# Token sums and column sums of squares on GpSimd, low halves on VectorE, from the output projection on

### What is the reference?

```python
x = x + attn(layernorm(x))      # x: (16, 2048, 1024) float32, 4 heads of 256
x = x + ffn(layernorm(x))

# attn: q, k, v = x @ Wq.T, x @ Wk.T, x @ Wv.T
#   causal softmax(q k^T) v, without a scale
#   sq = elu(q) + 1;  A_mem = (sq @ mem) / (sq @ z + 1e-6);  g = sigmoid(betas)
#   out = (g * A_mem + (1 - g) * softmax_part) @ Wo.T + bo
# ffn (eight groups, m = 4096 tokens each; no activation between the layers):
#   h2 = (x @ W1.T + b1) @ W2.T + b2
```

### What was edited?

Operands of the token generations 2 and 3 (read by the two units W) and 4 and 5 (read by the units F) change hands. VectorE now forms their low halves, but for operands 0 and 1 of generation 2, which GpSimd forms inside attention as before. GpSimd now forms the sums t1 to t4 of these generations, and the column sums of squares s2 beside the column sums s1 that it had. Generations 0 and 1 (Q, K, V) keep the split of before. The arithmetic is the same. The semaphores are renamed (d_t1 to t_sum1, p_op to lo_op, d_s2 to p_s2), and two waits are added: before t2 on all t4 of the generation before, and before t4 on t2 of the same generation, since the engine may have changed.

```diff
--- before.py
+++ after.py
...
@@ -964,10 +964,10 @@
                 wait_final(e, u, ei)
                 if ei >= 3:
                     pr = ei - 3
-                    e.wait_ge(d_s2, 14 * w + (1 if pr == 0 else 4 if pr == 4
+                    e.wait_ge(p_s2, 14 * w + (1 if pr == 0 else 4 if pr == 4
                                               else acc_no(pr)))
                 elif m >= 3:
-                    e.wait_ge(d_s2, 14 * w)
+                    e.wait_ge(p_s2, 14 * w)
                 if ei == 0:
                     e.wait_ge(d_ev, 64 * (u // 10 + 1))
                 e.activation(sqr[m % 3][:],
...
@@ -1287,11 +1287,16 @@
                 e.reciprocal(rt[:], rt[:]).then_inc(d_rs, 1)
         if s < hi:
             for gi, c in sums(s, -1, 0):
-                vector_t12(e, gi, c)
+                if gi % 6 < 2:
+                    token_t12(e, gi, c)
             for gi, c in sums(s, 1, 2):
-                vector_t34(e, gi, c)
+                if gi % 6 < 2:
+                    token_t34(e, gi, c)
             for gi, c in norms(s):
                 vector_norm(e, gi, c)
+            for gi, k, c in convs(s):
+                if gi % 6 >= 2:
+                    low_half(e, gi, k, c)
         for u, ei in finals(s, 1, lo, hi):
             if kind(u) == "Q":
                 n = 16 * qkv_no(u) + ei
@@ -1316,24 +1321,6 @@
                 e.scalar_tensor_tensor(el[m % 5][:], cf[n % 5][:], 0.0,
                                        el[m % 5][:], op0=OP.max, op1=OP.add
                                        ).then_inc(d_sq, 1)
-        for u, ei in finals(s, 2, lo, hi):
-            if kind(u) == "W" and ei not in (0, 4):
-                w = 2 * (u // 10) + u % 2
-                m = 16 * w + ei
-                th = out_at(ei)[1]
-                e.wait_ge(a_sq, m + 1)
-                if ei == 1:
-                    if w > 0:
-                        e.wait_ge(pe_cs, 4 * w)
-                    e.wait_ge(pe_xt, 32 * (u // 10 + 1))
-                if ei in (1, 5):
-                    e.tensor_tensor(s2[th][:], sqr[(m - 1) % 3][:], sqr[m % 3][:],
-                                    op=OP.add).then_inc(d_s2, 1)
-                else:
-                    pr = 3 if ei == 8 else 6 if ei == 12 else acc_no(ei) - 1
-                    e.wait_ge(d_s2, 14 * w + pr)
-                    e.tensor_tensor(s2[th][:], s2[th][:], sqr[m % 3][:], op=OP.add
-                                    ).then_inc(d_s2, 1)
         if s >= hi or s < 0:
             return
         u, r = s // SLOTS, s % SLOTS
...
@@ -1408,11 +1395,11 @@
             e.tensor_tensor(out, pb[4 + p][:], cu[p][:], op=OP.add
                             ).then_inc(d_c12, 1)
 
-    def vector_t12(e, gi, c):
+    def token_t12(e, gi, c):
         g = src_of(gi)
-        e.wait_ge(p_op[gi % 2], conv_no(gi, 0, c))
+        e.wait_ge(lo_op[gi % 2], conv_no(gi, 0, c))
         e.tensor_tensor(g[c][:, 0:512], g[c][:, 512:1024], g[c][:, 0:512],
-                        op=OP.subtract).then_inc(d_t1, 1)
+                        op=OP.subtract).then_inc(t_sum1, 1)
         if gi % 6 in (2, 3):
             e.wait_ge(ld_g[4 + c], 16 * (load_no(gi) + 1))
         else:
@@ -1421,18 +1408,21 @@
             e.wait_ge(pe_mt, 16 * (gi // 6 + 1))
             e.wait_ge(p_sub, NT * (gi // 6 + 1))
         elif gi > 0:
-            e.wait_ge(p_op[(gi - 1) % 2], conv_no(gi - 1, 2, 3))
-        e.wait_ge(d_t1, 4 * gi + c + 1)
+            e.wait_ge(lo_op[(gi - 1) % 2], conv_no(gi - 1, 2, 3))
+        e.wait_ge(t_sum1, 4 * gi + c + 1)
+        if gi > 0:
+            e.wait_ge(t_sum4, 4 * gi)
         e.tensor_tensor(t2b[c][:], g[4 + c][:, 512:1024], g[c][:, 0:512],
-                        op=OP.subtract).then_inc(d_t2, 1)
-
-    def vector_t34(e, gi, c):
+                        op=OP.subtract).then_inc(t_sum2, 1)
+
+    def token_t34(e, gi, c):
         g = src_of(gi)
-        e.wait_ge(p_op[gi % 2], conv_no(gi, 1, c))
+        e.wait_ge(lo_op[gi % 2], conv_no(gi, 1, c))
+        e.wait_ge(t_sum2, 4 * gi + c + 1)
         e.tensor_tensor(g[4 + c][:, 0:512], g[4 + c][:, 0:512], t2b[c][:],
-                        op=OP.subtract).then_inc(d_t4, 1)
+                        op=OP.subtract).then_inc(t_sum4, 1)
         e.tensor_tensor(g[c][:, 512:1024], g[4 + c][:, 512:1024],
-                        g[c][:, 512:1024], op=OP.subtract).then_inc(d_t3, 1)
+                        g[c][:, 512:1024], op=OP.subtract).then_inc(t_sum3, 1)
 
     def vector_norm(e, gi, c):
         g = src_of(gi)
...
@@ -1668,7 +1658,7 @@
 
         w = 2 * (u // 10) + u % 10 - 7
         e.wait_ge(p_s1, 14 * (w + 1))
-        e.wait_ge(d_s2, 14 * (w + 1))
+        e.wait_ge(p_s2, 14 * (w + 1))
         for v, acc in enumerate((s1[h], s2[h])):
             e.wait_ge(d_c11, 4 * u + 2 * h + v + 1)
             e.matmul(pb[4 + 2 * h + v][:], oned[:, 0:1].to_broadcast([128, 128]),
@@ -1840,16 +1830,23 @@
         else:
             e.tensor_tensor(a12, a12, a11, op=OP.subtract).then_inc(p_fsum, 1)
 
-    def gpsimd_conv(e, gi, k, c):
+    def low_half(e, gi, k, c):
         o = opnd(gi, k)
         e.wait_ge(a_op[gi % 2], conv_no(gi, k, c))
         e.tensor_tensor(lo_of(o, c), quarter(gi, k, c), hi_of(o, c),
-                        op=OP.subtract).then_inc(p_op[gi % 2], 1)
+                        op=OP.subtract).then_inc(lo_op[gi % 2], 1)
 
     def gpsimd_slot(e, s, lo, hi):
         if s < hi:
+            for gi, c in sums(s, -1, 0):
+                if gi % 6 >= 2:
+                    token_t12(e, gi, c)
+            for gi, c in sums(s, 1, 2):
+                if gi % 6 >= 2:
+                    token_t34(e, gi, c)
             for gi, k, c in convs(s):
-                gpsimd_conv(e, gi, k, c)
+                if gi % 6 < 2:
+                    low_half(e, gi, k, c)
             u, r = s // SLOTS, s % SLOTS
             if s >= 0 and kind(u) == "V" and r == 0:
                 b, blk = u // 10, half_no(u) % 2
@@ -1898,6 +1895,24 @@
                     e.wait_ge(p_s1, 14 * w + pr)
                     e.tensor_tensor(s1[th][:], s1[th][:], x1, op=OP.add
                                     ).then_inc(p_s1, 1)
+        for u, ei in finals(s, 2, lo, hi):
+            if kind(u) == "W" and ei not in (0, 4):
+                w = 2 * (u // 10) + u % 2
+                m = 16 * w + ei
+                th = out_at(ei)[1]
+                e.wait_ge(a_sq, m + 1)
+                if ei == 1:
+                    if w > 0:
+                        e.wait_ge(pe_cs, 4 * w)
+                    e.wait_ge(pe_xt, 32 * (u // 10 + 1))
+                if ei in (1, 5):
+                    e.tensor_tensor(s2[th][:], sqr[(m - 1) % 3][:], sqr[m % 3][:],
+                                    op=OP.add).then_inc(p_s2, 1)
+                else:
+                    pr = 3 if ei == 8 else 6 if ei == 12 else acc_no(ei) - 1
+                    e.wait_ge(p_s2, 14 * w + pr)
+                    e.tensor_tensor(s2[th][:], s2[th][:], sqr[m % 3][:], op=OP.add
+                                    ).then_inc(p_s2, 1)
         for u, ei in finals(s, 5, lo, hi):
             if kind(u) == "Q":
                 m = 16 * half_no(u) + ei
@@ -1916,9 +1931,9 @@
             e.tensor_tensor(sb[x % NS][:, q0:512], sb[x % NS][:, q0:512],
                             mbb[N % 3][:, q0:512], op=OP.add).then_inc(p_sub, 1)
         if t in (151, 154, 157, 160):
-            gpsimd_conv(e, 6 * b + 2, 0, (t - 151) // 3)
+            low_half(e, 6 * b + 2, 0, (t - 151) // 3)
         if t in (168, 170, 172, 174):
-            gpsimd_conv(e, 6 * b + 2, 1, (t - 168) // 2)
+            low_half(e, 6 * b + 2, 1, (t - 168) // 2)
         if b == 0:
             i, j = prep_time(t)
             if i is not None:
...
```

More of the change, by code:

```diff
@@ L371, in _build_nc @@
     d_nr = sem("d_nr")
[L372 to L375, removed]
+    t_sum1 = sem("t_sum1")
+    t_sum2 = sem("t_sum2")
+    t_sum3 = sem("t_sum3")
+    t_sum4 = sem("t_sum4")
     a_op = [sem(f"a_op{i}") for i in range(2)]
-    p_op = [sem(f"p_op{i}") for i in range(2)]
+    lo_op = [sem(f"lo_op{i}") for i in range(2)]
     pe_u = sem("pe_u")
@@ L427, in _build_nc @@
     a_sq = sem("a_sq")
-    d_s2 = sem("d_s2")
+    p_s2 = sem("p_s2")
     p_s1 = sem("p_s1")
@@ L637, in sync_slot @@
                 else:
-                    e.wait_ge(p_op[1], conv_no(gi - 2, 6, 3))
+                    e.wait_ge(lo_op[1], conv_no(gi - 2, 6, 3))
                 e.dma_start(out=g0[c][:],
@@ L654, in sync_slot @@
             if s >= 0 and i == 2 and r == 7:
-                e.wait_ge(d_t4, 4 * 6 * b + 4)
-                e.wait_ge(p_op[0], conv_no(6 * b, 2, 3))
+                e.wait_ge(t_sum4, 4 * 6 * b + 4)
+                e.wait_ge(lo_op[0], conv_no(6 * b, 2, 3))
                 sync_rn_load(e, half_no(u) + 1)
             if i == 9 and b == 0 and r == 8:
-                e.wait_ge(d_t4, 4 * (6 * b + 5) + 4)
-                e.wait_ge(p_op[1], conv_no(6 * b + 5, 2, 3))
```

(26 more changed lines are left out.)

### What did one profiled run look like?

How to read it: one execution, slowest core, us unless ns; L and a number is a source line. 1 busy time by engine, 2 the same in 40 slices (tenths; PEclk the granted TensorE clock), 3 DMA queues, 4 the chain that set the end, 5 groups by cost and what they waited for, 6 DMA issues and landing times.

```text
span 2793.4 us, 50111 instructions; the slowest of 8 cores (2772.0 to 2793.4 us)
## 1 busy us (share of the span) xinstructions
PE 2697.0 (97%) x14896; PEld 1451.3 (52%) x14896; DVE 1736.7 (62%) x2426; ACT 1260.8 (45%) x2377; POOL 1549.4 (55%) x1188
## 2 busy tenths in 40 slices
PE   8999999999999999999999899999999999999999
PEld 3434444444446666765444344444457777754444
DVE  7778855455237767776887663562156665677973
ACT  5643244254246656663322252353256666643320
POOL 3447655276227766876865373383244254467762
PEclk9999999999999999999999999999999999999999
DMA  8889768658855444356668778566742321357665
GB/s 236 228 247 256 227 204 234 211 154 242 256 194 173 135 152 123 100 162 216 209 186 239 226 230 253 162 188 197 208 165 99 129 77 40 99 165 240 191 214 171
DMA packets 184313, 519.50 MB, mean 186 GB/s; under 512 B 20336, under 2 KB 36976, under 8 KB 160368
## 3 DMA queue, kind: packets, MB, share of 16 engines
q1 hardware_dynamic: 184048, 516.30, 61.4%
HBM read 357.79 MB, written 158.43 MB: 185 GB/s over the span
## 4 chain that ended last, share of the span: by engine, by line
PE 73%; DVE 9%; DMA 8%; issue 6%; POOL 2%; ACT 1%; SPq 1%; DVEq 0%; ACTq 0%; POOLq 0%
PE pb L1658 16%; PE pb L1660 15%; PE pb L1662 15%; PE pb L1710 10%; PE pb L1761 4%; PE pb L1764 3%; PE pb L1767 3%; PE pb L1567 2%; DMA bnt<-x 1%; DMA fsb<-wvt 1%; DMA ws<-pob 1%; DMA ws<-fob 1%; DVE bacc L1155 1%; DVE pt L1490 1%; PE pb L1686 1%
## 5 line engine op out<-in xcount | busy, mean ns | idle before, releaser
L1658 PE MATMUL pb<-op,wrg 128*128 128x512 bf16 x1728 | 658.6, 381 | 23.1 <-POOL op L1846 13.2
L1660 PE MATMUL pb<-op,wrg 128*128 128x512 bf16 x1728 | 658.2, 381 | 0.0
L1662 PE MATMUL pb<-op,wrg 128*128 128x512 bf16 x1728 | 658.0, 381 | 0.0
L1916 POOL TENSOR_TENSOR s<-s,mb 128x512 f32<-128x512 f32 (+1 forms) x320 | 400.7, 1282 | 237.6 <-ACT mb L1059 237.6
L1846 POOL TENSOR_TENSOR op<-g,op 128x512 bf16<-128x512 f32 x272 | 369.3, 1376 | 227.5 <-ACT op L1038 227.5
L1710 PE MATMUL pb<-hbq,hbk 128*128 128x512 bf16 (+3 forms) x1920 | 406.1, 348 | 7.1 <-DVE mx L1482 5.6
L1567 PE MATMUL pb<-w2b,w1r 128*128 128x512 bf16 x1536 | 338.3, 383 | 22.6 <-POOL w2b L1818 12.7
L1761 PE MATMUL pb<-hbv,pt 128*128 128x257 bf16 x1088 | 297.7, 274 | 21.8 <-DVE mix L1512 19.0
L1490 DVE TENSOR_TENSOR pt<-s,pt 128x512 bf16<-128x512 f32 (+1 forms) x320 | 278.3, 871 | 63.6 <-ACT s L1091 61.9
L1764 PE MATMUL pb<-hbv,pt 128*128 128x256 bf16 x1088 | 299.0, 275 | 0.0
L1767 PE MATMUL pb<-hbv,pt 128*128 128x257 bf16 x1088 | 296.9, 273 | 0.0
(11 more groups left out here) (138 smaller groups left out, 4345.1 us busy)
## 6 DMA issues: line engine op xcount, KB each, us to landing
wrg<-ws SPq DMA_DIRECT2D x140, 1024.0 KB, 6.7
ws<-fob SPq DMA_DIRECT2D x84, 256.0 KB, 8.9
v_s<-vo SPq DMA_DIRECT2D x64, 257.0 KB, 4.4
hbv<-v_s SPq DMA_DIRECT2D x8, 2056.0 KB, 9.5
w1f<-w SPq DMA_DIRECT2D x32, 512.0 KB, 7.4
w2f<-w2t SPq DMA_DIRECT2D x64, 256.0 KB, 7.6
bnt<-x SPq DMA_DIRECT2D x32, 512.0 KB, 6.6
g<-xt SPq DMA_DIRECT2D x32, 512.0 KB, 9.8
```

Of the source, the lines that this page charges most:

```text
L1658: e.matmul(acc[:], lh, rh, start=(fresh and c == 0), stop=False, skip_group_check=True)
L1660: e.matmul(acc[:], lh, rl, start=False, stop=False, skip_group_check=True)
L1662: inst = e.matmul(acc[:], ll, rh, start=False, stop=(c == 3), skip_group_check=True)
L1916: e.tensor_tensor(sb[x % NS][:, q0:512], sb[x % NS][:, q0:512], mbb[N % 3][:, q0:512], op=OP.add).then_inc(p_sub, 1)
```

### How long did it take before?

| what | value |
|---|---|
| median of 3 runs | 2805.28 us (2805.15 to 2822.01) |
| the profiled execution | 2795.12 us, span 2793.4 us on core 0 |
| PE, DVE, ACT, POOL busy | 97%, 62%, 45%, 55% |
| chain that ended last, by engine | PE 73%, DVE 9%, DMA 8%, issue 6%, POOL 2% |
| core 0, 1280 to 1350 us (unit W): PE, DVE, POOL busy in 70 us | 65.16, 51.61, 52.62 us |
| core 0, 1350 to 1420 us: the same | 70.00, 63.86, 51.90 us |
| core 0, 1420 to 1490 us: the same | 65.44, 62.30, 55.02 us |
| core 0, 2710 to 2793 us (last unit, F): the same in 83 us | 79.74, 35.50, 23.16 us |
| granted TensorE clock, mean of core 0 | 0.991 |

### What happened to the run time?

Run time went up by 1.0%.

The changed kernel took 2834.66 and 2841.73 us, where the kernel before took 2805.15 to 2822.01 us: ratio 1.0103 (95% interval 1.0068 to 1.0139). Timed again later, nine runs beside the kernel before, the same kernel gave 1.0064 (1.0040 to 1.0089), 2825.61 to 2840.81 us. The two intervals overlap at about 20 us.

The account below looks back on a forecast made before the run. TensorE was taken to bound the kernel where the change acts, busy some 65 to 70 of every 70 us in units W and F. Loss 40 less 8 given back makes 32 us on 2805: 2837 us, range 2803 to 2866.

Parts of the forecast that it names:

- the chain of column sums at a unit's end: End of each unit W: GpSimd's added sums make TensorE wait for column sums, about 9 us before adjustments.
- growth 17.6 us: GpSimd at a unit W's end: ten low halves (13.9 us) out, nineteen float32 sums (31.5 us) in.
- The price of 1.66 us: GpSimd at a unit W's end: each added float32 sum takes 1.660 us, as s1 did before.
- 5 us of idle: GpSimd's stretch at a unit W's end: some 5 us of idle can be filled by added work.
- its way to the other side: Float32 sums on GpSimd run near 1.26 us, 30 take 38 us, the backlog just fits: 2798 us, no gain over 1%.
- a little at the low halves of the next unit: After a unit W, ScalarE's square ring waits for GpSimd, delaying casts and low halves: part of the wait moves, adding a little.
- the 2.6 us that the prediction counted: Column sums at ends of W: TensorE already waited 2.6 us per batch, subtracted from the new wait.
- 10 us at each of four ends: Ends of units W, both batches: TensorE loses 10 us at each of four, 40 us in all.
- The removed waits for low halves: TensorE's waits for GpSimd's low halves: at most about 10 us to give back, 8 us taken in the sum.
- the units F were to lose nothing: Units F: GpSimd's load is light, so nothing is lost there.

### Why was the prediction right, and what it mis-sized?

**The cause.** The change made the kernel about 20 us slower (1.0103, and 1.0064 when timed again) because GpSimd is overloaded at the end of the output projection. In the second of its units (unit 7) GpSimd's stretch from the first column sum to the last grew from 33.6 to 44.9 us and its busy time in it from 30.1 to 43.8 us, eight low halves out, eleven sums of squares and eight token sums in. TensorE's first use of the column sums follows the last of them by 1.3 us. When the running column sums of the values were cut to one column of 512, with all order and hand-overs kept, that stretch took 33.6 us again, the waits of 9.6 us went, the time from one set of column sums to the next fell from 91.9 to 78.5 us, and the kernel from 1.0064 to 0.9942 of before.

**GpSimd's load decides, not its share of the span.** So the prediction argued, from the chain of column sums at a unit's end, and so it was: GpSimd was busier before (55% of the span) than after (53%).

**The size of the load.** The prediction took ten low halves out of GpSimd's stretch in the first unit and put nineteen float32 sums in, at 1.66 us each: growth 17.6 us. Measured there: 12.3 us (busy 30.6 us before, 42.8 now). The nineteen sums took 27.9 us and not 31.5, and the ten running column sums that were there already fell from 16.3 to 14.3 us. The price of 1.66 us came from the column sums of before; in the new mix they took 1.43 us. A sum mostly takes either 1.26 or 1.72 us, and VectorE now stood idle more beside them: in the second unit it was busy 33.2 of 33.6 us before and 25.4 of 44.9 us now. That its idleness is the reason was not tried alone. The prediction also let the new work fill 5 us of idle, where the stretch had 3.8 us and 2.3 us of it stayed. The first column sum of before at 1.26 us, which the prediction had kept for its way to the other side, was a price that came often, but not often enough.

**Where TensorE feels it.** Predicted: at the column sums, and a little at the low halves of the next unit, because ScalarE's three buffers for squares now wait for GpSimd and its casts stand behind the squares. Measured behind the second unit: the order of size is the other way round, 9.66 us at a low half and 1.12 us at the column sums. Over both units of the second batch the waits at the column sums did not grow at all. They were 6.0 us before on core 0 (the 2.6 us that the prediction counted, and the 3.4 us of the first line below, which it did not) and 5.5 us now on core 7, as the other two lines show:

```profile
PE pb L1674 <- DVE yo L1388: 3.4, 2, 2.0
PE pb L1664 <- DVE g L1375: 3.8, 2, 3.3
PE pb L1664 <- DVE yo L1375: 1.7, 2, 1.1
```

With five buffers instead of three the one turned into the other: 9.55 us at the column sums and none at the low half at that border, 6 us per batch less from one set of column sums to the next, and 7 us less in the kernel's time.

**The step that missed: 10 us at each of four ends.** The ends of the two units are not alike. The prediction put the same 10 us at the end of each unit of the output projection, in both batches. From attention to unit 7's column sums the time grew by 1.5 and 1.7 us, from there to unit 8's by 12.4 and 9.5 us. In the first unit GpSimd was late before the change too: its first column sum of the second half started 53.9 us after the last matmul of attention (2538.4 less 2484.5), and starts 47.1 us after it now (2568.5 less 2521.4), probably since it has no low halves to form ahead of it; that reason was not tried alone. That head start pays for the 8 us by which the burst and its hand-over grew (38.4 to 46.5 us from its first sum to TensorE's use). In the second unit there is none, 43.6 before and 46.1 after, and there it waited 26.9 us for VectorE, which had just scaled the tokens by the layernorm between its evictions. Four ends at 10 us were 40; measured were 25.

**What was to be given back.** The removed waits for low halves were to give back 8 us, and the units F were to lose nothing. Behind unit 8's column sums the second batch got 3 us back. In the first batch they went into another wait: near the end of its units F TensorE waits for VectorE's eviction, 5.7 us before and 9.1 us now (medians over the cores), and there VectorE has low halves to form between the products of the next layernorm. The prediction looked at GpSimd's load in F and not at VectorE's.

**How much of the number was luck.** The predicted 2837 us came out as 2834.66 and 2841.73. But some 7 us of the difference of the traces lay in the folding of the weights, which the change does not touch, and the later timing puts the cost nearer 18 us than 32, which is within 1% of before. In the sum a growth taken too large was offset in part by a head start and a loss in F that it left out. The mechanism was right; so close a number was partly luck.

**Was one half of the change good?** With the sums of squares alone on GpSimd the ratio was 1.0210, with the exchange of low halves and token sums alone 1.0138, with both 1.0064. In the exchange alone VectorE was busy 35.5 of 39 us in the critical stretch. Neither of the two engines is spare there: before, VectorE was busy 63.86 of 70 us and GpSimd 51.90 around the border of units 6 and 7. ScalarE was busy 24.54 of those 70 us; no run moved work to it. Moving work between the first two can only help where the receiver has room within those 40 us.

**Contention is part of the price.** In the changed kernel VectorE's low half took 0.63 to 0.68 us in the stretch where GpSimd had nothing to do (2646 to 2661 us) and mostly 1.09 to 1.75 us beside GpSimd's sums; evictions from PSUM took 0.68 us in both. The Trainium skill, SBUF — State Buffer, section "Who interferes with whom", says that a VectorE instruction with two SBUF inputs contends with a GpSimd instruction that reads SBUF, and one with at most one does not, outside the modes that use two ports. The trace agrees on both.

### What carries over to other kernels?

Price a move between engines in the busiest stretch of the receiver, between the first input that arrives and the first consumer, and not by shares of the span. Then look which in-order engines stand between the receiver and the bottleneck: a small ring of buffers freed by a late engine also delays everything that its writer has queued behind it, and a wait that is taken away there turns up at the next consumer if the load stays. And price two places of the same code apart: at the first GpSimd now started 7 us earlier and TensorE lost about 1.5 us, at the second it had no such head start and TensorE lost 9.5 to 12.4 us.

### What did the runs show of the hardware?

A float32 sum of 128x512 on GpSimd mostly takes one of two times, about 1.26 or about 1.72 us. Of 133 such sums from 2480 us on in the changed kernel (core 7), 63 took the first, 55 the second and 13 a time between them; the other two, which ran beside the last of VectorE's products that scale the tokens, took 2.72 and 2.06 us. An average from one mix of neighbours was 16% too high for another (1.660 us taken, 1.43 met).

TensorE's granted clock fell in the long wait. Core 7 of the changed kernel; a row has the stretch and its length, then the busy time of TensorE, its weight load, VectorE, ScalarE and GpSimd with the number of instructions, and the granted clock as the third number from the end:

```profile
2675.00:2682.00 7.00, 7.00 (x34) 3.14 (x32) 2.79 (x3) 1.77 (x3) 6.80 (x7) 1.00 0.86 328
2690.00:2693.50 3.50, 0.00 (x0) 0.00 (x0) 0.96 (x2) 1.14 (x2) 3.30 (x3) 0.50 0.00 0
2693.50:2697.50 4.00, 3.92 (x10) 1.48 (x11) 0.33 (x1) 0.61 (x2) 4.00 (x4) 0.50 0.17 66
2697.50:2701.50 4.00, 4.00 (x20) 1.73 (x19) 3.37 (x4) 3.91 (x9) 4.00 (x4) 0.97 0.03 6
```

Before the wait of 9.66 us TensorE was busy without a gap at a clock of 1.00, the level of 2.4 GHz. In the last 3.5 us of the wait, in which no matmul ran, the clock was 0.50, the lower level of 1.2 GHz, and it stayed there for the first 4 us of work: 10 matmuls where the next 4 us had 20. So this wait cost about 2 us more than it shows.
